# Two of the third group's four diagonal blocks written by VectorE

**Profiler page.** The page is one execution under the profiler, slowest core; times in us unless marked ns, Lnnn a source line. Parts: engine busy times, 40 slices in busy tenths (PEclk is TensorE's granted clock), DMA queues, the critical chain, the costliest instruction groups (busy, mean ns, idle before and its releaser), DMA issues.

```text
span 321.0 us, 9377 instructions
## 1 busy us (share of the span) xinstructions
PE 248.1 (77%) x3981; PEld 190.9 (59%) x3981; DVE 209.6 (65%) x356; ACT 160.2 (50%) x278; POOL 133.4 (42%) x136
## 2 busy tenths in 40 slices
PE   2849944646389897988988998989799796866773
PEld 2715833425248686857867886777588585634632
DVE  0207457873039878998898699889768974961220
ACT  1513307550336557484956577395829544581021
POOL 8420314250772415651943385164518434431300
PEclk9876975555989999999999799999979995989989
DMA  5995987799679728996996799679967956004201
GB/s 169 373 248 145 227 181 194 178 236 212 109 185 199 204 34 247 234 227 144 282 229 191 190 257 243 160 228 234 244 161 192 231 162 173 3 1 80 102 0 65
DMA packets 62360, 57.60 MB, mean 179 GB/s; under 512 B 27008, under 2 KB 47536, under 8 KB 62190
## 3 DMA queue, kind: packets, MB, share of 16 engines
q1 hardware_dynamic: 57710, 54.68, 67.9%
q10 hardware_dynamic: 4352, 2.10, 4.3%
q0 software_dynamic: 256, 0.22, 0.2%
HBM read 17.79 MB, written 8.92 MB: 83 GB/s over the span
## 4 chain that ended last, share of the span: by engine, by line
PE 28%; DVE 18%; SPq 17%; issue 13%; DMA 9%; ACT 7%; POOL 5%; ACTq 2%; POOLq 0%; DVEq 0%
PE psum L1076 7%; SPq L299 6%; SPq L373 5%; DMA gram<-part_l 5%; ACT diag L611 5%; PE psum L1046 4%; DMA o_t<-o_rows 3%; PE psum L1008 3%; DVE z L772 3%; PE psum L1030 3%; DVE row_max L769 3%; PE psum L1086 3%; PE psum L1127 2%; DVE x L818 2%; DVE o_rows L801 2%
## 5 line engine op out<-in xcount | busy, mean ns | idle before, releaser
L611 ACT ACTIVATE diag<-z_t 32x512 f32<-32x512 f32 x128 | 80.1, 626 | 19.2 <-DVE z_t L789 16.6
L483 POOL TENSOR_TENSOR z<-z,row_inv 128x512 f32<-128x512 f32 x32 | 34.9, 1091 | 110.5 <-DVE row_inv L782 110.5
L600 ACT ACTIVATE z<-z 128x512 f32<-128x512 f32 x32 | 20.2, 631 | 75.2 <-DVE z L772 68.9
L1030 PE MATMUL psum<-gram 98*32 98x32 bf16 x2048 | 38.6, 245 | 16.2 <-DMA gram<-part_l 6.3
L1046 PE MATMUL psum<-diag,keys_v 128*16 128x128 f32 x1024 | 36.7, 293 | 18.6 <-ACT diag L611 18.6
L1030 PEld LDWEIGHTS psum<-gram 98*32 98x32 bf16 x2048 | 35.2, 159 | 22.9 <-issue 15.3
L1046 PEld LDWEIGHTS psum<-diag,keys_v 128*16 128x16 f32 x1024 | 28.2, 112 | 27.4 <-ACT diag L611 18.5
L801 DVE COPY o_rows<-psum 128x512 f32<-128x512 f32 x32 | 33.8, 1057 | 8.2 <-PE psum L1046 7.9
L1076 PE MATMUL psum<-o_t,w_mod 128*128 128x256 f32 x128 | 31.0, 397 | 7.7 <-DMA o_t<-o_rows 6.4
L1008 PE MATMUL psum<-x_t,w_mod 128*128 128x256 f32 x128 | 36.1, 445 | 0.4 <-DVE w_mod L908 0.4
L1076 PEld LDWEIGHTS psum<-o_t,w_mod 128*128 128x128 f32 x128 | 24.8, 199 | 13.6 <-DMA o_t<-o_rows 8.0
(11 more groups left out here) (115 smaller groups left out, 332.6 us busy)
## 6 DMA issues: line engine op xcount, KB each, us to landing
gram<-part_h SPq DMA_DIRECT2D x48, 264.0 KB, 5.7
gram<-part_m SPq DMA_DIRECT2D x32, 264.0 KB, 7.1
gram<-part_l SPq DMA_DIRECT2D x16, 264.0 KB, 7.7
x_in<-in_x_dram SPq DMA_DIRECT2D x8, 512.0 KB, 5.4
keys_dram<-keys SPq DMA_DIRECT2D x32, 128.0 KB, 5.5
keys_v<-keys_dram SPq DMA_DIRECT2D x8, 512.0 KB, 3.9
out_dram<-out_sb SPq DMA_DIRECT2D x8, 512.0 KB, 4.2
gram<-in_L_cond_W_dec_dram SPq DMA_DIRECT2D x1, 3855.0 KB, 16.7
```

Of the source, the lines that this page charges most:

```text
L483: pool.tensor_tensor(z[:, b], z[:, b], row_inv[:, b, :].unsqueeze(2).to_broadcast([P, GC, 32]), ALU.mult).then_inc(norm_done, 1)
L611: act.activation(diag[r, b, :, r], z_t[r, b], ACT.Copy).then_inc(diag_done, 1)
L1030: last = mm(psum[32 * q:32 * q + 32, SC + n % 2, 32 * g:32 * g + 32], left[:, :, q * G + grp], right[:, :, q * G + grp], start=True, stop= ...
```

**Timings so far.**

| what | before |
|---|---|
| time, median of 3 (us) | 324.63 (324.51 to 325.65) |
| the profiled execution (us) | 322.75, span 321.0 |
| TensorE matmul busy (us, share) | 248.1 (77%) |
| VectorE busy (us, share) | 209.6 (65%) |
| ScalarE busy (us, share) | 160.2 (50%) |
| GpSimd busy (us, share) | 133.4 (42%) |
| the 128 block copies on ScalarE (us, each ns) | 80.1, 626 |
| TensorE idle for these blocks (us, times) | 18.6, 11 |

**Reference program.**

```
kx = modulated_linear(x, s, k_aff_w, k_aff_b, k_w, k_b).reshape(B, N, H, D)   # H = 16 heads, D = 16
q = k = v = kx
scores = einsum('bnhd,bnjd->bnhj', q, k) / sqrt(D)
A = softmax(scores, axis=-1)
out = einsum('bnhj,bnjd->bnhd', A, v).reshape(B, N, F)
out = modulated_linear(out, s, o_aff_w, o_aff_b, o_w, o_b)
# x = x + out; then three more layers:
# x + clip(modulated linear), x + up(relu(down(x))), x + x @ (U V) + bias
```

**Modification.** In every step but the last, VectorE writes blocks 2 and 3 of the group with n = 2 behind its own transpose of it, and ScalarE writes blocks 0 and 1 only. The semaphore `diag_done` still gets four increments for each group. The other groups and the last step stay as they were.

```diff
+        def shared(s, n):
+
+            return n == 2 and not s.i == STEPS - 1
...
-                for q in range(4):
+                for q in range(2 if shared(s, n) else 4):
                     r = slice(32 * q, 32 * q + 32)
                     act.activation(diag[r, b, :, r], z_t[r, b], ACT.Copy).then_inc(diag_done, 1)
...
+            def spread_half(s, n):
+
+                k = CH * s.i + n
+                dve.wait_ge(zt_done, k + 1)
+                dve.wait_ge(av_mm, k - 1)
+                dve.wait_ge(diag_done, 4 * k)
+                for q in (2, 3):
+                    r = slice(32 * q, 32 * q + 32)
+                    dve.tensor_copy(diag[r, n % 2, :, r], z_t[r, n % 2]).then_inc(diag_done, 1)
...
                 if "B" in stages and not ends:
                     shift(s, 3)
                     transpose(s, 2)
+                    spread_half(s, 2)
                     row_sums(s, 3)
                     o_evacuate(s, 0)
                     transpose(s, 3)
```

**Predicted.** The prediction took VectorE to set the pace where the change acts. It counted 0.8 us lost in four steps, 3.2 us, so 324.6 + 3.2 = 327.8 us, with a range of 325.3 to 330.3 us.

**After the run.** Slower: a run takes 1.9% more time than it did.

The changed kernel takes 330.37 us (median of 6 runs, 327.33 to 332.64); the kernel before takes 324.25 us beside it (median of 6, 323.5 to 325.65). The ratio is 1.0193, 95% interval 1.014 to 1.0246: slower by 6.3 us, with an interval of 4.5 to 8.0 us. The profiled execution took 327.33 us (span 325.6), 4.6 us over that of before, and is the fastest of the six.

The account below looks back on a forecast made before the run.

Parts of the forecast that it names:

- That two copies cost 0.9 us: On VectorE ahead of row_sum of the last group: 0.35 to 0.6 us for a 32x512 copy, together 0.9 us.
- That the product of the third group would start up to 0.9 us earlier: On TensorE: with two of four blocks, 1.28 of 2.57 us, off ScalarE, this product can start up to 0.9 us earlier.
- That VectorE did not wait for the product, and nobody could use it earlier: In the step around 195 us, VectorE's evacuations run back to back; the gain has no reader, VectorE regains some 0.1 us.
- Which steps pass the delay on: Of seven changed steps, four pay 0.8 us; the second's 0.41 us wait pays part, around 224 us the delay is hidden.
- the landing of gram: Around 224 us the chain goes through this landing, 9.22 us, so a delay of VectorE in that step is hidden.
- the sum of 0.8 us in four steps, 3.2 us: The whole predicted loss: VectorE's delay counted as 0.8 us in four steps, 3.2 us added to 324.6 us.

**Why the prediction was right on the side and short in size.**

The forecast was 327.8 us, slower by 3.2 us, in a range up to 330.3 us. Measured were 330.37 us, slower by 6.3 us (4.5 to 8.0).

**The main cause: VectorE's own time.** VectorE set the pace behind its transpose of the third group, and the change put 0.87 us of block copies into that stretch in seven of eight steps. Two copies of the same size to a place that nobody reads, with ScalarE still writing all four blocks, lengthened the stretch from that transpose to the last evacuation of a step from 9.45 to 10.3 us in the third to fifth steps, exactly as the change did; by the time they made the kernel slower by themselves (ratio 1.0132, 1.0036 to 1.0228, from four runs). Six such copies, three times the time, made it slower by some 17 us (ratio 1.0535, 1.0417 to 1.0653), with nothing taken off ScalarE.

**That two copies cost 0.9 us.** Right: 0.87 us, 0.42 us a copy. GpSimd's normalisation and the last transpose moved along, with 0.28 us of idle time ahead of it, 0.24 us before.

**That the product of the third group would start up to 0.9 us earlier.** Wrong. It started 3.64 us behind the transpose, before it was 3.54 us. The product also waits for VectorE to evacuate the first group out of the same bank of PSUM, and the copies stand ahead of that evacuation. TensorE's idle time before these products was 19.0 us, against 18.6 us; only what ended it had changed: ScalarE's blocks ended 18.6 us of it before, and 10.1 us after.

**That VectorE did not wait for the product, and nobody could use it earlier.** Right in its outcome for the third to fifth steps, not in its reading. VectorE's evacuations of the second and of the third group start 1.14 us apart in the kernel before and 0.87 us apart in the changed one: the later one had waited for the product. With two of the four blocks left out and no copies on VectorE, the product started 2.82 us behind the transpose, the stretch stayed at 9.44 to 9.49 us in the third to fifth steps, and the kernel was not measurably faster (ratio 0.9944, 0.9865 to 1.0022). What VectorE gained in the evacuations (1.93 us for the two instead of 2.20) it lost again: it reached its two x_res multiplications earlier, and they took 1.95 us instead of 1.68 beside GpSimd's w_mod (the first of them 1.56 us instead of 1.29, the second 0.48 us in both). In the second and seventh steps the stretch did become shorter, by 0.3 and 0.5 us. The Trainium skill's page "Advanced Engine Details and Errata", section "VectorE Performance Modes", says that the second port of VectorE to SBUF is shared with GpSimd, and that GpSimd's instructions and those of VectorE that use both ports hinder each other; these times agree with it, though no run here took GpSimd's work away.

**Which steps pass the delay on.** The prediction excepted two of the seven steps with reasons, the second (partly) and the sixth, and then counted four of the remaining five without saying which it left out or why. The traces make it the first, so there the count was not reasoned, and its being right is luck. Six spare copies in the first, second and sixth steps, 2.6 us in each, cost about 2.8 us in all (ratio 1.0086, 1.0025 to 1.0147), where passing all of it on would have cost 7.8 us. In the first step TensorE waits for GpSimd anyway (to the next step's transpose of the third group 45.3 to 46.7 us without a copy, 46.7 and 46.8 us with six). In the sixth TensorE has an idle stretch of 2.1 to 3.0 us in which it waits for nothing the profile shows. The reason that the prediction gave for the sixth, the landing of gram, was not the one in the chain of the changed kernel. How much of the delay is hidden there stays open: the stretch was 10.14 us in the kernel before and 11.49 us in the changed one, but 11.23 and 13.28 us in two kernels that had no copy in that step.

**The step that failed: the sum of 0.8 us in four steps, 3.2 us.** Its term is right in size where VectorE alone sets the length of the stretch: 0.86, 0.83 and 0.84 us in the third, fourth and fifth steps. But the sum charges the second step nothing for the part that its wait does not pay, and that took 0.5 us (9.78 to 10.29). It takes 0.8 us of VectorE's time for the seventh step, but there VectorE's time is hidden: with two spare copies alone the step grew by 0.08 us. And it has no term for TensorE's clock. In the seventh step the stretch grew by 1.65 us in the changed kernel, and the same again with the change in the third, fourth, fifth and seventh steps only. TensorE waited 1.33 us for VectorE's first evacuation, and in the 2.0 us from the end of that wait its granted clock was 0.54, where it had been 1.00. The product took 1.89 us instead of 1.08, and VectorE waited 1.75 us for the last product.

That a delay of VectorE can cost more than itself through TensorE's clock is seen with three times the added time: 2.6 us of copies in the third step lengthened it by 4.55 us, with TensorE at a granted clock of 0.50 behind a wait of 2.97 us for VectorE. By the times, six copies cost some 17 us in seven steps and some 2.8 us in the first, second and sixth alone; that leaves some 14 us for four steps, 3.6 us in each. That the clock fell in the seventh step through the change is seen in two traces, but not shown to be due to the split: with the spare copies a wait of 1.34 us kept the clock at 1.00, and a wait of 1.23 us did in the kernel before.

**What stays open.** The growth of these stretches in the second to fifth and in the seventh step is 4.7 us (0.51 + 0.86 + 0.83 + 0.84 + 1.65), less than the 6.3 us. The traced execution of the changed kernel was the fastest of its six, and what the other five lost beyond it no trace shows. The traced executions also differ by 4.6 us, but that the two agree is chance: the rest of the trace moved by more. From the transpose of the second step to that of the last, the changed kernel took 7.1 us longer (179.9 against 172.8 us), 6.0 us of it in the stretches with 1.35 us of the sixth step's; it had reached its first such transpose 2.1 us sooner. Between the stretches the fourth and fifth steps lost 1.6 and 1.9 us. There two products of 16 matmuls ran at the lower clock: one took 6.67 us in the fourth step (5.41 us before, 3.72 us with two spare copies), the other 5.41 us in the fifth, behind a wait of 2.76 us for the transfer of o_rows (3.72 us before, behind 0.99 us). The mean granted clock from that second to that last transpose was 0.94 in the changed kernel, 0.96 before and 0.97 with two spare copies, where the same time grew by 2.4 us only. So the clock is a likely part of the missing microseconds, but it is not shown to come from the change: it was 0.93 with two blocks left out and no copies. Neither is it settled why the clock fell in the seventh step with blocks shared and not with spare copies; there is one trace of each kernel.

**What to carry to other kernels.**

Before work is moved from a waited-for engine to another, look at whether the receiver is idle in that stretch: here VectorE ran from the transpose to the last evacuation with 0.24 us of idle time, so the 0.87 us given to it came back as 0.83 to 0.86 us in the steps that it paced. A wait has several conditions, and the profile names only the one that came last; read the code for the next one, which takes over once the first is met earlier (here the bank of PSUM). And a bottleneck's delay can cost more than its own length, if TensorE goes idle meanwhile and falls to the lower clock.

**What the runs showed of the hardware.**

A copy of 32x512 float32 within SBUF took VectorE 0.42 us and ScalarE 0.63 us. The Trainium skill's page "VectorE: DVE Perf Modes", section "The TRN2 errata — SBUF-src ops pay a fixed extra latency per instruction", gives 58 cycles plus the elements over the speed-up at 0.96 GHz for an operation within SBUF, and says that this comes out too short and that the measured fixed term is about 150 cycles. By an estimate from it with two elements a cycle, the first is (58 + 256) / 0.96 = 0.33 us and the second (150 + 256) / 0.96 = 0.42 us; the trace agrees with the second.

The same product of 32 matmuls took 1.08 us at a granted clock of 1.00 and 1.91 us at 0.50, that is at 2.4 and at 1.2 GHz. Of two waits in the same place of the program, one of 1.33 us was followed by a granted clock of 0.54 over 2.0 us, and one of 1.34 us by 1.00.

TensorE stood idle for 2.1 to 3.0 us before the same matmul of the sixth step in all eight traces, for nothing that the profile shows.
